# Read-backs one batch later in cross-attention; the self-attention steps reordered

### What does this kernel compute?

```python
x = x + cross_attention(layernorm(x), ctx)   # 16 heads, 257 keys; the 257th key is the "last key"
x = x + self_attention(layernorm(x))         # 16 query heads, 4 key heads, 32 positions, causal
x = x + routed_moe(layernorm(x))             # 8 experts, the best 2 of each row

# cross-attention, the part that matters here
scores = einsum('bhsr,bhlr->bhsl', q_r, k_r)
attn = softmax(scores, axis=-1)
ctx_c = einsum('bhsl,bld->bhsd', attn, kv_rope)
# self-attention
out = einsum('bhts,bhsd->bhtd', masked_softmax(scores), v) ; out = out @ wo.T
```

### What does the change do?

In cross-attention SyncE's helper is split: `store_end(n)` stores the weight of batch n, `share_end(n)` reads it back. The loop now stores batch n and then reads back batch n-1, ahead of the store of the product and the loads. In self-attention the four transposes of the key weights share one bank and one step; the normalisation of the first half ("nm") and its weighted values ("oT") move ahead by one query projection ("qT"); the next head's key weights and its first query weights move in front of the second scores.

```diff
-                def share_end(n):
+                def store_end(n):
                     u = n % BUFS
                     sp.wait_ge(end_done, n + 1)
                     sp.dma_start(sh.end_dram[n], end[:, u]).then_inc(end_out[u], 16)
+
+                def share_end(n):
+                    u = n % BUFS
                     if n >= BUFS:
                         sp.wait_ge(free, job["av", *divmod(n - BUFS, GB)] + 1)
                     sp.wait_ge(end_out[u], 16 * (n // BUFS + 1))
...
                 for n in range(B):
                     i, b = divmod(n, GB)
+                    store_end(n)
+                    if n > 0:
+                        share_end(n - 1)
                     if n >= LAG:
                         store(n - LAG)
                     if b == 0 and i + 1 < SG:
                         load_keys(i + 1, 0)
                         load_keys(i + 1, 1)
-                    share_end(n)
                     if i == SG - 1:
                         load_wo(b)
+                share_end(B - 1)
                 for n in range(B - LAG, B):
                     store(n)
...
         def qk_weights(j):
-            return [("wkT", j, c) for c in range(DCH)] + [("wqT", j, c) for c in range(DCH)]
+            return [("wkT", j)] + [("wqT", j, c) for c in range(DCH)]
...
-            steps += [("qT", j, 0, 1), ("sc", j, 0), ("mx", j, 0), ("qT", j, 1, 1), ("qT", j, 2, 1), ("nm", j, 0), ("qT", j, 3, 1)]
-            steps += mixed(j, 0) + [("sc", j, 1), ("mx", j, 1)] + more[:DCH + 1] + [("out", j, 0)] + more[DCH + 1:DCH + 2]
-            steps += [("out", j, 1), ("nm", j, 1)] + more[DCH + 2:DCH + 3] + [("out", j, 2)] + mixed(j, 1)
-            steps += [("out", j, 3)] + more[DCH + 3:]
+            steps += [("qT", j, 0, 1), ("sc", j, 0), ("mx", j, 0), ("qT", j, 1, 1), ("nm", j, 0), ("qT", j, 2, 1)]
+            steps += mixed(j, 0) + [("qT", j, 3, 1)] + more[:2] + [("sc", j, 1), ("mx", j, 1), ("out", j, 0)] + more[2:3]
+            steps += [("out", j, 1), ("nm", j, 1)] + more[3:4] + [("out", j, 2)] + mixed(j, 1)
+            steps += [("out", j, 3)] + more[4:]
...
                     elif s[0] == "wkT":
-                        _, j, c = s
-                        pe.wait_ge(wk_in, 16 * (j + 1))
-                        mm = nc.tensor.transpose(bank[:, 0:P], wk[:, c * P:(c + 1) * P], sh.ident[:, :])
+                        pe.wait_ge(wk_in, 16 * (s[1] + 1))
+                        for c in range(DCH):
+                            mm = nc.tensor.transpose(bank[:, c * P:(c + 1) * P], wk[:, c * P:(c + 1) * P], sh.ident[:, :])
```

More of the change, by code:

```diff
@@ L1074, in _ @@
                     elif s[0] == "wkT":
-                        nc.scalar.copy(wkT_hi[:, s[2]], bank[:, 0:P]).then_inc(hi_done, 1)
+                        nc.scalar.copy(wkT_hi[:, :, :], bank[:, :].rearrange("p (c k) -> p c k", c=DCH)).then_inc(hi_done, 1)
                     elif s[0] == "wqT":
@@ L1118, in _ @@
                     elif s[0] == "wkT":
-                        split_lo(nc, wkT_lo[:, s[2]], bank[:, 0:P], wkT_hi[:, s[2]]).then_inc(free, 1)
+                        split_lo(nc, wkT_lo[:, :, :], bank[:, :].rearrange("p (c k) -> p c k", c=DCH), wkT_hi[:, :, :]).then_inc(free, 1)
                     elif s[0] == "wqT":
@@ L1167, in _ @@
                     source = {"sc": lambda: ("qT", s[1], G - 1, s[2]), "out": lambda: ("oT", s[1], s[2] // (NT // 2), BT - 1),
-                              "kT": lambda: ("wkT", s[1], DCH - 1), "qT": lambda: ("wqT", s[1], DCH - 1)}.get(s[0])
+                              "kT": lambda: ("wkT", s[1]), "qT": lambda: ("wqT", s[1], DCH - 1)}.get(s[0])
                     settled = [] if source is None else [by_dve[source()]]
```

### Where does the old version spend its time?

How to read it: one execution, slowest core, us unless ns; L and a number is a source line. 1 busy time by engine, 2 the same in 40 slices (tenths; PEclk the granted TensorE clock), 3 DMA queues, 4 the chain that set the end, 5 groups by cost and what they waited for, 6 DMA issues and landing times. The chain is left out here.

```text
span 1089.0 us, 15847 instructions
## 1 busy us (share of the span) xinstructions
PE 1016.4 (93%) x5804; PEld 846.4 (78%) x5805; DVE 621.4 (57%) x1080; ACT 389.7 (36%) x743; POOL 334.4 (31%) x257
## 2 busy tenths in 40 slices
PE   8799999986599999999999998889999999999997
PEld 8798888875358887878777786778888888888886
DVE  4657787884365544473746547682366545557271
ACT  3356766673142311120211212331245525445251
POOL 0258686842010000000000000245155453556262
PEclk9899999997699999999999999789999999999999
DMA  9413333354652204101111001665175644666300
GB/s 334 144 42 88 106 98 99 98 154 118 197 206 80 78 1 144 39 11 39 40 49 40 1 1 49 230 217 185 41 241 174 221 178 135 204 226 225 96 23 26
DMA packets 76455, 127.28 MB, mean 117 GB/s; under 512 B 12679, under 2 KB 25703, under 8 KB 75376
## 3 DMA queue, kind: packets, MB, share of 16 engines
q1 hardware_dynamic: 70480, 111.85, 31.9%
q0 software_dynamic: 4880, 12.59, 3.6%
q10 hardware_dynamic: 1040, 2.10, 0.6%
HBM read 112.03 MB, written 17.89 MB: 119 GB/s over the span
## 5 line engine op out<-in xcount | busy, mean ns | idle before, releaser
L66 PE MATMUL f_up<-f_w_hi,f_xT_lo 128*128 128x512 f32 x320 | 128.4, 401 | 1.4 <-DVE f_xT_lo L61 1.4
L68 PE MATMUL f_up<-f_w_hi,f_xT_hi 128*128 128x512 f32 x320 | 125.0, 391 | 0.0
L67 PE MATMUL f_up<-f_w_lo,f_xT_hi 128*128 128x512 f32 x320 | 124.7, 390 | 0.0
L1348 DVE TENSOR_TENSOR f_w_lo<-f_raw,f_w_hi 128x1024 fp32r<-128x1024 f32 (+1 forms) x59 | 106.5, 1836 | 3.0 <-issue 1.9
L1348 POOL TENSOR_TENSOR f_w_lo<-f_raw,f_w_hi 128x2048 fp32r<-128x2048 f32 x18 | 98.3, 5486 | 28.3 <-ACT f_w_hi L1444 28.3
L1444 ACT CAST f_w_hi<-f_raw 128x2048 fp32r<-128x2048 f32 x48 | 91.8, 1915 | 37.9 <-PE f_up L68 18.3
L1057 POOL COPY s_v<-s_v_all 128x1024 f32<-128x1024 f32 x4 | 4.2, 1040 | 307.1 <-PE s_ring L68 307.1
L627 ACT ACTIVATE x_attn<-x_score,x_negmax 128x257 f32<-128x257 f32 x128 | 59.0, 474 | 54.6 <-DVE x_negmax L655 54.6
L66 PEld LDWEIGHTS f_up<-f_w_hi,f_xT_lo 128*128 128x128 f32 x320 | 60.2, 188 | 13.1 <-DVE f_xT_lo L61 1.6
L68 PEld LDWEIGHTS f_up<-f_w_hi,f_xT_hi 128*128 128x128 f32 x320 | 60.1, 188 | 12.9
L67 PEld LDWEIGHTS f_up<-f_w_lo,f_xT_hi 128*128 128x128 f32 x320 | 60.2, 188 | 11.3
(11 more groups left out here) (309 smaller groups left out, 2541.1 us busy)
## 6 DMA issues: line engine op xcount, KB each, us to landing
f_raw<-in_w SPq DMA_DIRECT2D x32, 1024.0 KB, 5.2
f_raw<-in_ffn_wo SPq DMA_DIRECT2D x16, 1024.0 KB, 7.3
ctx_out<-ctx_tile SPq DMA_DIRECT2D x32, 256.0 KB, 4.9
o_raw<-ctx_out SPq DMA_DIRECT2D x8, 1024.0 KB, 4.9
x_more_end<-last_key_weights SPq DMA_DIRECT2D x22, 256.0 KB, 4.0
p_wq<-in_Wq SPq DMA_DIRECT2D x4, 1024.0 KB, 10.1
x_raw<-in_ctx SPq DMA_DIRECT2D x32, 128.0 KB, 3.0
o_wo<-in_Wo SPq DMA_DIRECT2D x16, 256.0 KB, 4.8
```

The costliest lines, as they stand in the source:

```text
L66: nc.tensor.matmul(out, lhs_lo, rhs_hi, start=first, stop=False)
L67: nc.tensor.matmul(out, lhs_hi, rhs_lo, start=False, stop=False)
L68: return nc.tensor.matmul(out, lhs_hi, rhs_hi, start=False, stop=last)
L1348: return engine.tensor_tensor(w_lo[:, p, at], raw[:, p, at], w_hi[:, p, at].bitcast(F32), ALU.subtract)
```

### What were the times without the change?

| what | before |
|---|---|
| median of three runs | 1088.42 us |
| profiled execution, its span | 1090.77 us, 1089.0 us |
| TensorE busy | 1016.4 us (93%) |
| VectorE, ScalarE, GpSimd busy | 621.4, 389.7, 334.4 us |
| TensorE busy in 242.50 to 294.50 us, as eight stretches of 6.50 us | 4.67, 2.45, 4.34, 3.56, 4.60, 4.09, 2.43, 2.20 us |
| TensorE's granted clock in the same stretches | 1.00, 0.66, 0.76, 0.76, 0.50, 0.50, 0.76, 0.50 |
| one batch of the last group on TensorE: product from 239.56, transposes from 241.02, scores from 241.81 to 243.49 | 3.93 us |
| VectorE waiting for the read-back of the last key's weights | 20.5 us, 5 times (22 of the 32 read-backs) |

### Did it help?

The kernel now needs 2.9% less time.

The kernel went from 1089.07 us to 1058.42 us (medians of four runs each; 1056.74 to 1058.96 after). The ratio is 0.9712, with a 95% interval of 0.9693 to 0.9732: about 31 us less. The profiled execution's span went from 1089.0 to 1056.1 us.

A forecast was written before the change was run, and what follows sets the result against it. The prediction took SyncE's queue, halted for store landings, to bound the last cross-attention group, and the DMA queues as the limit after the change. Sum: 1088.4 - 21 (cross-attention) - 4 (self-attention) = 1063 us, range 1056 to 1071.

The forecast's parts named there:

- The main cause: Last group of cross-attention: SyncE's queue, halted 6.3 us for each weight store's landing, sets the pace; one turn takes 8.1 us.
- cross-attention term: Last group of cross-attention: seven steps fall from 53.2 us to some 30 to 33, about 21 us less.
- the DMA queues as the limit: Cross-attention: store, read-back and projection weights, about 1 MB for each batch, squeezed into less time, so landings lengthen.
- steps of 4.5 to 5 us: Last group of cross-attention: four steps at 4.5 to 5 us each, before the tail.
- The tail: End of cross-attention: set by the last store and read-back, about 6.3 and 4.6 us after the last softmax.
- TensorE's clock: Last group of cross-attention: the clock falls less, as stretches with 0.50 and 0.66 are those where TensorE waits.
- The earlier groups cost nothing: Earlier cross-attention groups: a batch takes over 6 us, so the later read-back should cost nothing.
- Self-attention: Self-attention: waits ahead of TensorE's work shrink or go, counted as 4 us less.
- two listed waits: Self-attention: waits for the key weights' banks (2.7 us) and the first half's weighted values (2.3 us) should go.
- the wait for the transposed weights would stay: Self-attention: waits for the transposed weights (4.6 us) stay in part, since the normalisation moves up with its user.
- The sum: Whole kernel: 1088.4 - 21 - 4 = 1063 us.

### Why was the prediction right, and which steps of it missed?

**The main cause, as forecast: SyncE's queue no longer stands still for the whole landing of a store in each turn.** In the last group of cross-attention, eight batches, TensorE has 3.9 us of work for a batch, but one turn of SyncE's queue took about 8 us, of which some 6 were spent waiting for the last key's weight to land in DRAM before it could be read back. With the read-back one batch later the store has nearly landed when the queue comes to it, and the halt that is left was 0.3 to 1.9 us in the last turns. Seven batches (the seven steps from one emptied product to the last) take 27.8 us in place of 53.2. With the lag alone undone, and the store still first in the queue, they take 46.4 us and the kernel 1079.51 us, little better than the 1081.51 us of the kernel that has only the self-attention half of the change and the old queue. With the lag kept and the store in its old place they take 32.0 us and the kernel 1061.42 us. So the lag carries the gain; the place adds about 3 us. The change of the queue without that of self-attention was not run.

The wait itself has to stay: the Trainium skill, DMA: Bandwidth & Descriptors, section "Rules for kernel authors", has the issuer of a DMA that reads what an earlier one wrote wait for the earlier one's completion first. The traces agree in so far as a read-back leaves after its store's landing, with the lag too (the last store, issued at 257.17 us, landed after 4.3 us, and its read-back left at 261.57); leaving the wait out was not tried. What can be chosen is what the queue does meanwhile.

**Size of the cross-attention term: 21 us forecast, 25.3 measured.** Part of the difference is spread: with the old queue and only self-attention changed the seven batches took 50.2 us and not 53.2, and against that the gain is 22.4. The forecast had the DMA queues as the limit: the same transfers squeezed into less time, longer landings, steps of 4.5 to 5 us and a tail set by the last store and read-back. The steps missed: the first four took 4.1 us on average, close to TensorE's work. The squeeze came: the rate doubled from 134 to 263 GB/s and the DMA engines' busy share rose from 0.53 to 0.97. The landings lengthened little or not at all: the median of the read-backs went from 4.4 to 4.7 us and that of the projection weights' loads from 4.8 to 5.6, while that of the weight's store fell from 6.2 to 4.8. That shorter landing comes with the store's place: with the lag but the old place, behind the store of the product, the median was 6.6 us at 220 GB/s; with the old queue it was 6.2 us, and 5.4 us with only self-attention changed.

The tail was nearly right. From the issue of the last store to the last product it was 10.0 us (257.17 to 267.12), where the forecast had 6.3 and 4.6. The last product waited for TensorE, but its read-back had landed only 0.3 us earlier (issued at 261.57, landed after 5.2 us), and VectorE had waited 1.81 us for the read-back before that one.

**TensorE's clock: right, and part of that term.** The granted clock in the seven steps was 0.73 (full speed is 2.4 GHz, half is 1.2), with waits of up to 4.0 us between bursts of work; after it is 1.00. The start of the output projection, at half clock at first, became 1.3 us shorter.

**The earlier groups cost nothing: right.** From the first product to the last one ahead of the seven steps it was 148.7 us before (86.81 to 235.46) and 148.9 after (88.02 to 236.88). The reason given, over 6 us for a batch, is a mean that has the starts of the groups in it; most steps inside a group took 5.3 us. The 2.1 us lost ahead of the seven steps are 1.2 us from before the first product, most of it in a stretch where the granted clock was 0.78 in place of 0.86 and no changed instruction had yet a part, and a wait of 0.6 us for a read-back.

**Self-attention: right in direction, mis-sized, 4 us forecast and 9.5 measured.** The forecast counted two listed waits, 2.7 us for the key weights' split and 2.3 us for the weighted values' split. It left out two smaller ones of 0.8 us each, single transposes of the key and query weights waiting for a bank:

```profile
PE s_ring L1200 <- DVE s_o_lo L61: 0.8, 3, 0.3
PE s_ring L1205 <- DVE s_o_lo L61: 0.8, 3, 0.3
```

It also left out what is in no row of waits: four transposes of the key weights, each a step with a bank of its own. TensorE before, in the first head:

```profile
469.19 1.08 PE L1227 MATMUL logit_bank<-s_qT,s_kT 128*32 128x128 f32 x32
470.20 0.74 PE L1200 MATMUL s_ring<-ident,s_wk 128*128 128x128 f32 x3
471.21 0.33 PE L1200 MATMUL s_ring<-ident,s_wk 128*128 128x128 f32 x1 [0.27 <-DVE s_o_lo L61]
471.81 0.66 PE L1205 MATMUL s_ring<-ident,s_wq 128*128 128x128 f32 x4 [0.27 <-DVE s_o_lo L61]
472.41 0.51 PE L66 MATMUL s_ring<-s_woT_hi,s_o_lo 128*128 128x512 f32 x1
...
476.35 0.66 PE L1205 MATMUL s_ring<-ident,s_wq 128*128 128x128 f32 x4 [0.90 <-DVE s_wkT_lo L61]
```

And after:

```profile
444.68 0.60 PE L1206 MATMUL s_ring<-ident,s_wk 128*128 128x128 f32 x4
445.12 0.60 PE L1211 MATMUL s_ring<-ident,s_wq 128*128 128x128 f32 x4
445.65 1.08 PE L1233 MATMUL logit_bank<-s_qT,s_kT 128*32 128x128 f32 x32
446.66 0.51 PE L66 MATMUL s_ring<-s_woT_hi,s_o_lo 128*128 128x512 f32 x1
```

The four key transposes took 1.61 us with their waits (470.20 to 471.81) and take 0.44 in one step. Scores, key transposes and the first query transposes took 3.22 us ahead of the output product (469.19 to 472.41) and now take 1.98 (444.68 to 446.66). With the wait of 0.9 us for the key weights' split (at 476.35) gone too, that is 2.1 us. From head to head it is 2.25 us less (62.34 and 60.09), so 6.75 for the first three heads. The fourth gains 2.7: 1.3 from the wait of 2.1 us for the weighted values' split, now 0.8 for a query copy, and 1.4 from TensorE's clock, which had fallen after that wait:

```profile
659.40:663.60 4.20, 4.17 (x12) 3.32 (x13) 2.67 (x4) 0.63 (x1) 0.00 (x0) 0.66 0.00 0
```

After the same wait of 2.1 us with the old order and the key weights in one bank:

```profile
628.60:632.80 4.20, 4.20 (x18) 3.47 (x19) 3.74 (x6) 0.63 (x1) 0.00 (x0) 1.00 0.00 0
```

With the old order and the key weights in one bank the kernel took 1062.64 us, 4 us more than with both, and self-attention 208.3 us, about the middle of 213.2 and 203.7: order and bank each bring about half, if they add; the new order without the shared bank was not run. The part of the clock is not certain in that split: in this run the wait of 2.1 us was there and the clock stayed at 1.00. That the wait for the transposed weights would stay was right (4.6 and 4.7 us).

The two halves add: with the self-attention half alone the kernel took 1081.51 us against 1089.73, 8.2 us less, and the full change took off the other 22 to 23.

**The sum: closer than its terms.** Both terms were set too low, cross-attention by 1.4 to 4.3 us and self-attention by 5.5, and 3.3 us lost in stretches that the forecast left alone (2.1 ahead of the seven batches, 1.2 behind self-attention) made up for part of that. To that extent the closeness of 1063 to the measured 1058.42 us is luck.

### What carries over to other kernels?

A queue that issues in order and waits for one transfer to land before the next is an engine with a cycle time: add up its turn, landings included, and compare it with the work of one step on the busiest engine. If the turn is longer, move the dependent transfer to a later turn, so that the landing passes while other things are issued; changing its place within the turn helps little. For short steps that each take a buffer, read their starts in the timeline and not only the rows of waits.

### What did the runs show of the hardware?

- The landing of a store of 16 bytes per partition changed with its place in the queue. In the last seven batches, with the projection weights in the same queue, its median was 6.6 us behind the store of a product and 4.8 us ahead of it, both with the late read-back. In the group before, it was 4.0 us in the kernel before, 1.6 us after the full change, and 2.2 us with the late read-back in the old place: there the place is only a small part, and what the rest comes from is not shown.
- A much higher DMA rate lengthened the landing of that store by only 0.4 to 1.2 us: in the same place in the queue the median was 6.6 us at 220 GB/s (a DMA share of 0.86), and 6.2 and 5.4 us in two runs at 134 and 138 GB/s (0.53 and 0.49).
- A wait named after one transfer can have its cause in another: with store and read-back in the same turn VectorE waited 2.5 to 4.6 us for the store of a product, because that store stood behind SyncE's halt.
- The same wait of 2.1 us on TensorE was followed by a granted clock of 0.66 in one run and of 1.00 in another.
